# Graph layers on one core: ELU kept in PSUM, scaled maxima, an accumulating cast, and new ranks for the planned order

**Profile.** The page is one execution under the profiler, slowest core; times in us unless marked ns, Lnnn a source line. Parts: engine busy times, 40 slices in busy tenths (PEclk is TensorE's granted clock), DMA queues, the critical chain, the costliest instruction groups (busy, mean ns, idle before and its releaser), DMA issues. The chain is left out here.

```text
span 3073.0 us, 69484 instructions
## 1 busy us (share of the span) xinstructions
PE 2807.0 (91%) x22576; PEld 1518.7 (49%) x22576; DVE 2621.3 (85%) x8194; ACT 2663.6 (87%) x5079; POOL 2404.6 (78%) x2517
## 2 busy tenths in 40 slices
PE   5998999899999999999999999999999999999874
PEld 4443445455545555545545555554554555545443
DVE  6878788889888989988898998989989898998774
ACT  6668888978999989889998999998899998988873
POOL 6567688777888878798787878878788887867874
PEclk9999999999999999999999999999999999999977
DMA  7335556756656666666666666666665666655454
GB/s 173 81 84 100 115 126 122 131 115 126 130 121 128 135 132 131 125 124 128 130 130 134 132 121 124 129 136 130 132 131 116 130 135 129 133 115 113 97 122 84
DMA packets 1215802, 378.89 MB, mean 123 GB/s; under 512 B 1157712, under 2 KB 1194320, under 8 KB 1215440
## 3 DMA queue, kind: packets, MB, share of 16 engines
q1 hardware_dynamic: 1213616, 373.46, 59.6%
q10 hardware_dynamic: 1824, 0.99, 0.2%
HBM read 21.43 MB, written 16.78 MB: 12 GB/s over the span
## 5 line engine op out<-in xcount | busy, mean ns | idle before, releaser
L883 POOL TENSOR_TENSOR split_r<-prob_r,split_r 128x512 f16<-128x512 f32 x768 | 902.8, 1188 | 257.7 <-DVE split_r L1355 255.2
L1594 PE MATMUL bank_ps<-val_r,trans_r 128*128 128x64 f16 (+1 forms) x9216 | 640.9, 222 | 69.6 <-DMA trans_r<-split_r 68.4
L1314 DVE CUSTOM_DVE_ANT_0 unused<-bank_ps,neg_mask 128x512 bf16<-128x512 f32 x1024 | 651.5, 684 | 39.9 <-PE bank_ps L1528 38.0
L1594 PEld LDWEIGHTS bank_ps<-val_r,trans_r 128*128 128x128 f16 x9216 | 528.3, 99 | 298.4 <-issue 117.0
L1124 ACT ACTIVATE prob_r<-bank_ps 128x512 f32<-128x512 f32 x1024 | 568.3, 598 | 64.7 <-PE bank_ps L1546 60.6
L1355 DVE TENSOR_SCALAR_CACHE_REDUCE split_r<-prob_r 128x512 f16<-128x512 f32 x768 | 512.9, 677 | 102.1 <-issue 47.3
L1103 ACT ACTIVATE prob_r<-masked_r,low_r 128x512 f32<-128x512 f32 x768 | 542.7, 723 | 42.3 <-DVE low_r L1299 33.7
L1299 DVE CUSTOM_DVE_ANT_0 masked_r<-bank_ps,neg_mask 128x512 f32<-128x512 f32 x768 | 510.5, 681 | 64.9 <-ACT bank_ps L1092 31.6
L1554 PE MATMUL bank_ps<-prob_r,value_ones 128*64 128x512 f32 (+1 forms) x2048 | 550.9, 612 | 1.7 <-ACT prob_r L1124 0.5
L1545 PE MATMUL bank_ps<-stack 98*128 98x512 f16 x1024 | 394.5, 385 | 28.7 <-DVE low L1314 19.5
L1546 PE MATMUL bank_ps<-neg_mask_t,identb 128*128 128x512 bf16 x1024 | 391.3, 382 | 0.0
(11 more groups left out here) (147 smaller groups left out, 4604.0 us busy)
## 6 DMA issues: line engine op xcount, KB each, us to landing
stack<-qk SPq DMA_DIRECT2D x384, 128.0 KB, 2.4
xcur<-in_x_dram SPq DMA_DIRECT2D x32, 512.0 KB, 3.9
out_dram<-z SPq DMA_DIRECT2D x32, 512.0 KB, 3.6
trans_r<-split_r SPq DMA_TRANSPOSE x768, 2.8
xt_r<-split_r SPq DMA_TRANSPOSE x320, 2.8
stack<-low_rows SPq DMA_DIRECT2D x128, 4.0 KB
qk<-in_adj_dram SPq DMA_DIRECT2D x1, 1024.0 KB, 7.9
z<-in_L_gnn_W_dram SPq DMA_DIRECT2D x4, 256.0 KB, 12.4
```

The source lines that it names most:

```text
L883: nc.gpsimd.tensor_tensor(split_r[:, j, 1, :], prob_r[:, i, :], split_r[:, j, 0, :], ALU.subtract).then_inc(lo_done.sem, 1)
L1314: nc.vector.tensor_tensor_reduce(out=unused[:, nth % 2, :], in0=bank_ps[entry("bank", "sq", g, t, b, h)][:], in1=neg_mask[:, b, :], scale= ...
L1594: ins = nc.tensor.matmul(bank[:, at:at + width], trans_r[:, i, pp, jb, :], val(g, layer)[:, vp, jb, cols], start=(n == 0), stop=(n == len( ...
```

**Old kernel.**

| | before |
|---|---|
| time, median of 3 | 3075.41 us |
| the profiled execution: its own time, its span | 3074.77 us, 3073.0 us |
| TensorE matmul busy | 2807.0 us (91%) |
| VectorE busy | 2621.3 us (85%) |
| ScalarE busy | 2663.6 us (87%) |
| GpSimd busy | 2404.6 us (78%) |
| granted TensorE clock, mean | 0.977 |

**Computes.**

```python
# layer 0: GAT, one head
h = x @ W; e = leaky_relu(s1[:, :, None] + s2[:, None, :], 0.2)      # s1 = h.a1, s2 = h.a2
y = elu(softmax(where(adj > 0, e, -9e15)) @ h)
# layer 1: transformer block, 8 heads of 32
scores = where(adj > 0, q @ k.T / sqrt(32), -1e9); t = softmax(scores) @ v
x = layernorm(x + t, ln1_g, ln1_b)
y = layernorm(x + relu(x @ w1 + b1) @ w2 + b2, ln2_g, ln2_b)
# layer 2: GAT with 4 heads of 64, elu as in layer 0
# layer 3: e = leaky_relu((x @ W1) @ (x @ W2).T); y = relu(softmax(where(adj > 0, e, -1e12)) @ (x @ W3))
```

**Patch.** Layer 0: the exponential of ELU is written back into the accumulator bank instead of SBUF, and the minimum and sum read it from there. Layer 2: the division, the maximum and the residual stay in the accumulator bank, and the last sum writes SBUF. In both the bank is given back later. In layer 1 the row maxima are scaled by the constant of the reduction itself, and the factor that is zero for rows without neighbours goes from a VectorE multiply into the matrix that turns the maxima. Two casts get a sum as a side output that nothing reads. A semaphore increment ahead of the cast of the probabilities is dropped. The scheduler gets new durations from a table, and a new table of rank offsets, so that the order on every engine is another.

```diff
--- before.py
+++ after.py
     PAIR_COLS = 64 + D1 + 1
     LOW_SCALE = 2.0 ** -10
+    LOW_LIMIT = 60000.0
     TERMS = [(0, 0), (0, 1), (1, 0)]
     TURNED_BY_DMA = (0, 1, 2, 3, 'ffn')
...
-    LATER = {"add_0": 28, "add_1": 13, "add_3": 110, "ap_0": 49, "ap_1": -4, "ap_2": 4, "ap_3": 30, "ap_ffn": -75, "ap_out": 41,
...
+    LATER = {"add_0": 152, "add_1": 13, "add_3": -59, "ap_0": 116, "ap_1": 103, "ap_2": -8, "ap_3": -152, "ap_ffn": -25,
...
+    FIRST = {}
+    LAST = {}
+    SHIFT = {}
+    STEP = {"add_0": 1.22, "add_1": 1.23, "add_3": 1.23, "ap_0": 0.97, "ap_1": 0.99, "ap_2": 0.98, "ap_3": 0.98, "ap_ffn": 0.98,
...
     LEAD = 95.5
     tasks = {}
     first = {}
 
     def task(key, us, after, opens=(), closes=(), lands=0.0):
         kind = f"{key[0]}_{key[2]}" if key[0] in BY_STAGE else key[0]
-        tasks[key] = (ENGINE[key[0]], us, list(after), list(opens), list(closes), lands,
-                      (LEAD * key[1] + len(tasks) - first[key[1]] + LATER.get(kind, 0), len(tasks)))
+        later = LATER.get(kind, 0) + SHIFT.get(key[1], 0)
+        if key[1] < 2:
+            later += FIRST.get(kind, 0)
+        if key[1] >= GRAPHS - 5:
+            later += LAST.get(kind, 0)
+        tasks[key] = (ENGINE[key[0]], STEP.get(kind, us), list(after), list(opens), list(closes), lands,
+                      (LEAD * key[1] + len(tasks) - first[key[1]] + later, len(tasks)))
 
...
-                    task(("xd", *key), 1.25, [("x_lo", *key)], opens=[("xt", (g, phase))], closes=[entry], lands=2.7)
+                    task(("xd", *key), 1.25, [("x_lo", *key)], opens=[("xt", (g, phase))], closes=[entry], lands=1.6)
...
         def finish(layer):
             for p in range(HALF):
                 if layer == 1:
-                    task(("add", g, layer, p), 1.27, [("dp", g, j) for j in range(PAIRS)])
+                    task(("add", g, layer, p), 1.25, [("dp", g, j) for j in range(PAIRS)])
                     continue
                 entry = ("bank", ("acc", g, layer, p))
                 task(("rc", g, layer, p), 0.13, [("pv", g, *u) for u in units(layer) if u[2] // 2 == p])
                 if layer in (0, 3):
                     task(("fo", g, layer, p), {0: 1.45, 3: 0.72}[layer], [("rc", g, layer, p)] + done,
-                         opens=[("z", (g, "a0")), ("z", (g, "b0"))] if layer == 0 else [("z", (g, "a3"))], closes=[entry])
+                         opens=[("z", (g, "a0"))] if layer == 0 else [("z", (g, "a3"))], closes=[entry] if layer == 3 else [])
                 else:
-                    task(("dv", g, layer, p), 0.61, [("rc", g, layer, p)], opens=[("z", (g, "a2"))], closes=[entry])
+                    task(("dv", g, layer, p), 0.61, [("rc", g, layer, p)])
                 if layer == 0:
-                    task(("em", g, layer, p), 1.0, [("fo", g, layer, p)], closes=[("z", (g, "b0"))])
-                    task(("add", g, layer, p), 1.27, [("em", g, layer, p)])
+                    task(("em", g, layer, p), 0.62, [("fo", g, layer, p)], closes=[entry])
+                    task(("add", g, layer, p), 1.25, [("em", g, layer, p)])
                 elif layer == 2:
                     task(("el", g, p), 0.53, [("dv", g, layer, p)], opens=[("z", (g, "b2"))])
-                    task(("em", g, layer, p), 0.75, [("el", g, p)])
-                    task(("es", g, p), 1.15, [("em", g, layer, p)], closes=[("z", (g, "b2"))])
+                    task(("em", g, layer, p), 0.62, [("el", g, p)])
+                    task(("es", g, p), 0.62, [("em", g, layer, p)], opens=[("z", (g, "a2"))], closes=[("z", (g, "b2")), entry])
                 else:
-                    task(("add", g, layer, p), 1.27, [("fo", g, layer, p)])
+                    task(("add", g, layer, p), 1.25, [("fo", g, layer, p)])
...
         ident32 = sb("ident32", [P, P])
         identb = sb("identb", [P, P], bf16)
-        ident16 = sb("ident16", [P, P], f16)
         neg_mask = sb("neg_mask", [P, NB, N], bf16)
         neg_mask_t = sb("neg_mask_t", [P, NB, N], bf16)
         some_col = sb("some_col", [P, NB])
+        some_diag = sb("some_diag", [P, NB, P], f16)
         some_row = sb("some_row", [P, N], bf16)
...
-            return scaled.at(*key) if key[1] in (0, 3) else divided.at(*key)
+            if key[1] == 0:
+                return elu_max.at(*key)
+            return scaled.at(*key) if key[1] == 3 else elu_sum.at(key[0], key[2])
...
+                    was = prior("spread", g, layer, h)
+                    if was is not None:
+                        act.wait_ge(*leaky_done.last((*was, b) for b in range(NB)))
...
                 elif kind == "fo":
                     layer, p = key
                     act.wait_ge(*recip_done.at(g, layer, p))
-                    for use in ("a0", "b0") if layer == 0 else ("a3",):
-                        was = prior("z", g, use)
-                        if was is not None:
-                            act.wait_ge(*z_free(was))
+                    was = prior("z", g, f"a{layer}")
+                    if was is not None:
+                        act.wait_ge(*z_free(was))
                     bank = bank_ps[entry("bank", "acc", g, layer, p)]
                     for half in range(2):
                         b = 2 * p + half
...
                         by = rinv[s][:, b, COLUMN[layer]:COLUMN[layer] + 1]
                         ins = nc.scalar.activation(z(g, f"a{layer}")[:, b, :], acc, ACT.Relu, scale=by)
                         if layer == 0:
-                            ins = nc.scalar.activation(z(g, "b0")[:, b, :], acc, ACT.Exp, scale=by)
+                            ins = nc.scalar.activation(acc, acc, ACT.Exp, scale=by)
                     ins.then_inc(scaled.sem, 1)
                 elif kind == "el":
                     p, = key
...
                     was = prior("z", g, "b2")
                     if was is not None:
                         act.wait_ge(*z_free(was))
-                    nc.scalar.activation(z(g, "b2")[:, pair(p), :], z(g, "a2")[:, pair(p), :], ACT.Exp).then_inc(elu_exp.sem, 1)
+                    nc.scalar.activation(flat(z(g, "b2")[:, pair(p), :]), bank_ps[entry("bank", "acc", g, 2, p)][:],
+                                         ACT.Exp).then_inc(elu_exp.sem, 1)
                 else:
...
+                for b in range(NB):
+                    after(nc.vector.tensor_scalar(some_diag[:, b, :], ident32[:], some_col[:, b:b + 1], None, ALU.mult))
...
                     was = prior("proj", g, "f")
                     if was is not None:
                         dve.wait_ge(*proj_free(*was))
-                    nc.vector.tensor_copy(proj(g, "f")[:, n, 0, :], flat(z(g, "a1")[:, pair(n), :])).then_inc(hidden_hi.sem, 1)
+                    nth = hidden_hi.at(g, n)[1]
+                    if nth > 2:
+                        dve.wait_ge(hidden_hi.sem, nth - 2)
+                    nc.vector.tensor_scalar(proj(g, "f")[:, n, 0, :], flat(z(g, "a1")[:, pair(n), :]), 1.0, None, ALU.mult, ALU.add,
+                                            accum_out=spare[:, nth % 2:nth % 2 + 1]).then_inc(hidden_hi.sem, 1)
                 elif kind == "mk":
...
                         dve.wait_ge(largest_done.sem, nth - 2)
                     eng.sem_inc(masking, 1)
                     nc.vector.tensor_tensor_reduce(out=unused[:, nth % 2, :], in0=bank_ps[entry("bank", "sq", g, t, b, h)][:],
-                                                   in1=neg_mask[:, b, :], scale=-1.0, scalar=BIG, op0=ALU.add, op1=ALU.min,
+                                                   in1=neg_mask[:, b, :], scale=-LOW_SCALE, scalar=LOW_LIMIT, op0=ALU.add, op1=ALU.min,
                                                    accum_out=low[s][:, t, b, h:h + 1]).then_inc(largest_done.sem, 1)
                 elif kind == "mh":
                     t, = key
                     dve.wait_ge(*largest_done.last((g, t, b, h) for b in range(NB) for h in range(QUAD)))
-                    nc.vector.scalar_tensor_tensor(out=low[s][:, t], in0=low[s][:, t], scalar=LOW_SCALE,
-                                                   in1=some_col[:].unsqueeze(2).broadcast_to([P, NB, QUAD]),
-                                                   op0=ALU.mult, op1=ALU.mult).then_inc(low_chain, 1)
-                    low_links += 1
-                    dve.wait_ge(low_chain, low_links)
                     parts = low_parts[s][:, t]
-                    nc.vector.tensor_copy(parts[:, :, 0, :], low[s][:, t]).then_inc(low_chain, 1)
+                    nc.vector.tensor_scalar(parts[:, :, 0, :], low[s][:, t], 1.0, None, ALU.mult, ALU.add,
+                                            accum_out=spare[:, 2:3]).then_inc(low_chain, 1)
                     low_links += 1
                     dve.wait_ge(low_chain, low_links)
                     nc.vector.tensor_tensor(parts[:, :, 1, :], low[s][:, t], parts[:, :, 0, :],
...
                     col = COLUMN[layer] + h
-                    eng.sem_inc(masking, 1)
```

(81 more changed lines are left out.)

8 lines of the change are left out of this document (4 added, 4 removed), and 42 rows, old and new, of tables (LATER, STEP).

**Estimate beforehand.** The prediction took TensorE to bound the kernel. It counted 35 us from the new order, nearly nothing from VectorE's relief and no change in the drain: 3075 - 35 = 3040 us, 8 times in 10 between 2975 and 3090.

**After the run.** New time over old: 0.9683, so faster.

| | before | after |
|---|---|---|
| time, median | 3073.17 us (4 runs, 3067.58 to 3075.54) | 2976.29 us (4 runs, 2968.51 to 2978.58) |
| ratio | 1 | 0.9683, 95% interval 0.9659 to 0.9707 |
| span of the profiled execution | 3073.0 us | 2972.3 us |
| VectorE busy | 2621.3 us | 2560.7 us |
| GpSimd busy | 2404.6 us | 2345.3 us |

What follows compares the result with a forecast made beforehand.

Steps and rivals of the forecast that it cites:

- Nearly all of it is off the path, since VectorE has slack.: On VectorE, nearly 60 us of work goes away over 32 graphs, but nearly all of it gains no kernel time.
- the new order as a term of its own: In the middle, a fuller-queued order takes away about a third of TensorE's idle time: 9 us in 600, 35 us.
- The bound of 28 us in 600: In the middle, TensorE is busy 571.70 of 600 us, so at most about 28 us can be won there.
- The drain: In the last 173 us, where TensorE is little busy at lower clock: no change on balance, 10 us either way.
- near the 684 ns of the division: On VectorE, ELU passes of 1026, 990 and 734 ns come near 684 ns with one operand in an accumulator bank.
- The flag multiply and the cast: On VectorE, the flag multiply that is gone and the cast save some 0.4 us more for each graph.
- The way to the other side: New ranks and longer-held accumulators make TensorE wait 7% of the middle, not 5%: about 3120 us; chance of slower 0.25.

**Why the prediction was partly right and mostly wrong.**

**What was measured.** The kernel went from 3073.17 to 2976.29 us, ratio 0.9683 (0.9659 to 0.9707). The forecast was 3040 us, with 2975 to 3090 as its range; 2976 lies at the very edge of it. The direction was right, and the size of the gain, 35 us, was little more than a third of the 97 us measured.

**The main cause is the pair: cheaper VectorE passes, in an order planned for those passes.** Neither half alone makes the kernel faster by more than 0.2%.

| | passes as before | cheap passes |
|---|---|---|
| order of before | 3073.2 us | 3066.4 us |
| order of after | 3076.5 us | 2976.3 us |

The lower left is the kernel after with every pass at its old price (ratio to before 0.9999, interval 0.9987 to 1.001). The upper right is the kernel before with ELU on fewer columns and the other cheap passes (0.9982, 0.9967 to 0.9998, to the 3069.4 us of the kernel before beside it). It is a stand-in: it comes within 12 us of the kernel after in VectorE's busy time, but only to 26 of the 59 us less on GpSimd. The gain of 97 us is in the lower right cell only.

The left column has the same passes, but not the same work: in the new order they keep VectorE busy for 2711.9 us, in the old one for 2621.3, because more of them meet a GpSimd pass (of the small casts of the maxima from 400 to 2600 us, 46 of 48 begin inside a 128 x 512 GpSimd pass in the new order, 4 of 49 in the old one). The new order with only ELU, or only the passes of the maxima, put back has VectorE about as busy as the kernel before (2630.3 and 2628.7 us) and takes 3024.1 and 3016.8 us, some 50 us less than it. So the new order is not worthless by itself; with the old passes it loses in collisions what it wins elsewhere.

**The step that failed: "Nearly all of it is off the path, since VectorE has slack."** The prediction put VectorE's relief at nearly 60 us, and the page shows 2621.3 to 2560.7 us. Then it counted the relief as nothing. It did so from VectorE's 536 busy us in 600 of the kernel before. That reading held in the old order: there, 49 us less work on VectorE gave some 5 us, and VectorE's idle time ahead of the cast of the probabilities, mostly spent waiting for ScalarE's exponentials, rose from 75.6 to 101.5 us between 400 and 2600 us. In the new order it does not hold. A microsecond of VectorE in the passes of ELU and the maxima is worth 0.60 to 0.69 us of the kernel:

| new order, put back at old cost | VectorE busy | time | time lost per us of VectorE |
|---|---|---|---|
| nothing | 2560.7 us | 2976.3 us | |
| increments and FFN cast | 2573.4 us | 2976.2 us | 0 (13 us) |
| chain of the maxima | 2628.7 us | 3016.8 us | 0.60 |
| ELU | 2630.3 us | 3024.1 us | 0.69 |
| all of them | 2711.9 us | 3076.5 us | 0.66 |

The parts nearly add up: 48 us for ELU and 40 us for the maxima, of 100 us for all. With all of them VectorE was busy in 555.12 of 600 us in the middle. That it is VectorE's work and not GpSimd's that counts is shown for the maxima, with which GpSimd was as busy as after (2345.8 us); with ELU at its old cost GpSimd had 56 us more too. The 13 us more with the FFN cast and the increments back cost nothing, so the rate is not one for every pass.

**The second step that failed: the new order as a term of its own.** "An order planned with other durations that keeps the queues fuller should take away about a third of the middle idle: 9 us in 600, 35 us over some 2400 us." With the passes at their old price the new order took nothing away (3076.5 us), so as a term beside the passes this was 0, not 35 us. The two together took 44% of TensorE's idle time from 800 to 2600 us, 89.3 to 49.9 us, and TensorE did 2.9% more weight loads in that stretch (14395 for 13983).

**The bound of 28 us in 600 was the wrong measure, though it was not broken.** Idle time fell by 11.6 us in 600 us at 1400 us, 1.9%; the pace rose by 3.1%, 4800 matmuls for 4654. Busy time per matmul fell too, from 122.8 to 121.5 ns (from 122.3 to 121.6 ns over the 1800 us from 800 us on), at a granted clock of 1.00 in both and with like mean durations of single matmuls (220 ns for the value matmuls in both traces). So by the profile, in which the ends of matmuls are modelled, they overlap a little more, and what could be won was more than TensorE's idle time.

**The drain**, the last 173 us: "no change on balance, 10 us either way". Right within its margin: the last 849 weight loads took 173.3 us before, and the last 851 take 164.7 us after, 9 us less. By weight loads the first 800 us gave 27 us, the stretch to 2600 us 53 us, and the part behind it 21 us, of which these 9 us are less than half; the gain lies in the pace ahead of the drain.

**ELU passes "near the 684 ns of the division".** Right: 679, 679 and 689 ns.

**The flag multiply and the cast "some 0.4 us" for each graph.** Too small, though the sum of nearly 60 us came out (60.6 us measured). In the order of before all small parts together took 32 us off VectorE, 1 us for each graph, worth nothing there. In the order of after the maxima's passes at their old price cost VectorE 68 us, 2.1 us for each graph. There the flag multiply takes 477 ns (308 before), and the 128 x 16 cast mostly meets a GpSimd pass: 845 ns on average, against 251 ns before. What a pass costs depends on the order that it stands in.

**The way to the other side** was that the longer-held banks and all-new ranks make TensorE wait more. It did not happen here, but the risk was real and larger than its 3120 us: the new tables with the old work took 3282.7 us, and the old ranks with the new work 3262.5 us.

**What stays open.** Which dependence limits the old order once VectorE is relieved is not isolated: the trace shows more idle time of VectorE behind ScalarE and more waiting of TensorE for transposed probabilities (28.2 to 43.1 us), not the first link. GpSimd's full relief was not tried in the old order, nor was the accumulator form of ELU, and what the longer-held banks cost in the new one was not measured apart. No run shows how the new ranks were found. The scheduler itself plans 3067 us for the kernel before and 2817 us for the one after, so its plans are to be compared with each other and not with the chip.

**What to carry to other kernels.**

The busy share of an engine in a fixed, in-order plan, here near 90%, does not say whether cheaper passes on it will pay. It depends on the plan: they paid some 5 us in a plan made without them and 100 us in one made for them. So after a change of pass costs or buffer lives make the order anew, and judge the two together; a rank table taken over to other tasks made the kernel 6 to 7% slower than before. Before calling a busy share a bound, count the work done in a stretch (matmuls or weight loads) beside it.

**What the runs showed of the hardware.**

VectorE and GpSimd hold each other up. With the passes of the maxima back at their old price in the new order, a VectorE cast of 128 x 16 elements took a median of 1054 ns, up to 1196 ns. The 35 of 49 casts that were slow all began inside a 128 x 512 GpSimd pass (1149 to 1277 ns each) and ended 29 to 35 ns behind its end; the other 14 began outside of any and took 174 to 176 ns. In the form that also sums, the cast took 165 ns on average with an 83 ns read of the sum behind it, in the same place of the same order, and never over 171 ns. This agrees with the Trainium skill, "SBUF — State Buffer", section "Who interferes with whom": a cast can enter a mode that takes the port pair shared with GpSimd, the form that writes out its accumulator does not, and the one that comes second waits for the whole instruction of the first. The traces depart from that for GpSimd's 128 x 4 passes of about 1040 ns: in the kernel before, ten of these casts began inside one and still took 174 or 175 ns.

The same section says that a VectorE instruction with two SBUF inputs contends with a GpSimd instruction that reads SBUF, and that one with at most one SBUF input does not, outside the modes that use both ports. The traces agree: ELU passes with two SBUF inputs took 977 to 1185 ns on average in the new order, and with one input in an accumulator bank 679 to 689 ns. The second input costs nothing where GpSimd is still. In the kernel before, between 400 and 2600 us, 32 of the 96 ELU passes of the two longer kinds began with no GpSimd pass running and took 636 to 693 ns; the 60 that began inside a 128 x 512 GpSimd pass took a median of 1216 ns. So the accumulator bank saves the collisions, not work.

The gain is on both sides. GpSimd's split of the probabilities took 1188 ns before and 1159 ns after, and its pass that adds a bias row in the FFN takes 1576 ns on average in the new order with all passes at their old price, 1272 ns with the new ones:

```profile
L948 POOL TENSOR_TENSOR z<-z,row_fb 128x512 f32<-128x512 f32 x48 | 75.6, 1576 | 0.0
```

is the first of these two kernels, 400 to 2600 us, and

```profile
L947 POOL TENSOR_TENSOR z<-z,row_fb 128x512 f32<-128x512 f32 x50 | 63.5, 1272 | 0.0
```

the kernel after.

A semaphore increment as an instruction of its own on VectorE, 768 times and together with a plain FFN cast, costs nothing measurable (2976.22 against 2976.29 us).
